# A wait ahead of two weight loads: the feed forward queries and the bias weights are fetched after the first gather

## The chip, the cores and the metric

The kernel runs on the 8 cores of one Trainium2 chip. Each core computes the output of one batch element (256 tokens). The time is device microseconds of the slowest core, the median of several executions. A core has five engines: PE (TensorE, matrix products), DVE (VectorE), ACT (ScalarE), POOL (GpSimd) and SP (SyncE, here used only to issue transfers). Each runs its own list of instructions in order and waits for the others on semaphores. Transfers are done by 16 DMA engines per core; an instruction of SP, ACT or POOL only issues them.

## The reference

A language model tower of depth 1. Cut to what matters here:

```python
h = take(embeddings, x) @ project_kernel                    # x: 8 x 256 token ids, 128 -> 256 channels
# attention, linear, 32 heads of 8
qkv = relu(layernorm(h) @ qkv_weight.T)
vk = einsum('bnhe,bnhd->bhed', [v, 1], k)
vk_q = einsum('bhed,bnhd->bnhe', vk, q)
h = h + (vk_q[..., :8] / (vk_q[..., 8:] + eps)) @ proj_weight.T + proj_bias
# feed forward part: softmax attention, 16 heads of 16, over the keys of the query's own class
q, k, v = split(layernorm(h) @ W_qkv)
sim = mean over heads of cos(q[:, 5:], g)                    # g: a guide vector
sim = (sim - sim.min()) / (sim.max() - sim.min())            # min and max over all 8 batch elements
pos = sim > 0.9
... softmax attention among pos and among the rest, then @ W_proj + b_proj
```

Because the smallest and the largest similarity are taken over all batch elements, every core computes the guided queries of all 8 of them, and everything else only for its own.

## The kernel before, in words

A core works through 8 batches (its own is number 0) of 2 tiles of 128 tokens. The weights are folded ahead of time: since the embeddings have 128 channels, `tok_kernel` is centred (its column mean taken away, which does the mean of the layer norm) and multiplied into the attention weights (`qkv_emb`), so that a batch's queries, keys and values come straight from its gathered embeddings. In the same way the feed forward queries (`fq`, 256 columns of `ffn_qkv`, and 16 columns more for the guided cosine) are folded with the token weights (`gq_emb`) and with the attention's output weights (`gq_mix`, `gq_bias`, which need `aproj_b`, the output weights with the bias as a 257th column). Most products of float32 values are made as three products of a high and a low part, named `_hi` and `_lo`.

The order of the work is written out by hand for each engine. The head, up to the first batch, is this:

- SP (lines 269 to 274) issues the token ids, the three parts of the attention weights `aqkv` (keys, values, queries, 256 KB each), `fq` (256 KB) and `aproj_b` (257 KB); then it waits for the second gather (line 276) and issues `tok`, `aproj_t`, `b_attn`, `fkv`, `fproj` and `b_ffn`.
- POOL gathers the embeddings of a batch in two transfers of 64 KB (line 337, an indirect DMA each; `gathered[b]` counts them), the first batch as soon as the ids are there, later ones between constants it builds.
- PE runs warm-up products (line 1127), the Gram matrix of the token weights, the folds of the three parts of `aqkv` (line 1295), spreads the vector g (1298), turns the first batch's embeddings (`turn_embeddings(0)`, line 1135, which waits for `gathered[0]`), and takes the mean of `fq` (line 1301, which waits for `fq_half`). Behind it in the same list stand the variance products of batch 0 (line 1155), its keys, values and queries (1163, 1170), `turn_embeddings(1)`, the folds of `fq` (1314, which needs `bias_rep` and so `aproj_b`, then 1317 and 1323) and then the variance products of batch 1, 400 columns wide (1155 again).
- DVE takes the low parts of the folds (line 700), then `halve_queries` (line 719: it adds the two halves of `fq` into `fq_half`), the low part of the first embeddings (729), `centre_queries` (723), `guided_columns` (740) and, after the first variances, `sum_guided_columns` (746) and `repeat_bias` (734, the first reader of `aproj_b`).
- ACT takes the high parts of the folds (465) and of the embeddings (461).

Of the kernel before, what the change touches and what calls it, by code (L numbers as in the profile page):

```python
# [33 lines left out]
def lm_tower(nc, x, embeddings, tok_kernel, tok_kernel_t, attn_qkv_t, attn_proj_bias, attn_proj_t, attn_bias,  # L34
             ffn_g, ffn_qkv, ffn_proj, ffn_bias, out):
    NB, S = 8, 256
    T = S // P
# [23 lines left out]
    with ExitStack() as ctx:  # L61
# [7 lines left out]
        def sem(name):  # L69
            return ctx.enter_context(nc.semaphore(name))  # L70
# [129 lines left out]
        gathered = [sem(f"gathered{b}") for b in range(NB)]  # L200
# [65 lines left out]
        @block.sync  # L266
        def _(sp):

            sp.dma_start(ids[:, :], x).then_inc(ids_in, 16)
            for (bank, cols), landed in zip(FOLDS, (ak_in, av_in, aq_in)):  # L270
                sp.dma_start(aqkv[:, :, cols],
                             attn_qkv_t[:, cols].rearrange("(k p) n -> p k n", p=P)).then_inc(landed, 16)
            sp.dma_start(fq[:, :, 0:C], ffn_qkv[:, 0:C].rearrange("(k p) n -> p k n", p=P)).then_inc(fq_in, 16)
            sp.dma_start(aproj_b[:, :, :], attn_proj_bias.rearrange("(k p) n -> p k n", p=P)).then_inc(projb_in, 16)

            sp.wait_ge(gathered[1], 16 * T)
            sp.dma_start(tok[:, :], tok_kernel).then_inc(tok_in, 16)
            sp.dma_start(aproj_t[:, :, :], attn_proj_t.rearrange("(k p) n -> p k n", p=P)).then_inc(projt_in, 16)
            sp.dma_start(b_attn[:, :], attn_bias.unsqueeze(0).to_broadcast([P, C])).then_inc(bias_in, 16)
            sp.dma_start(fkv[:, :, :], ffn_qkv[:, C:3 * C].rearrange("(k p) n -> p k n", p=P)).then_inc(fkv_in, 16)  # L280
            sp.dma_start(fproj[:, :, :], ffn_proj.rearrange("(k p) n -> p k n", p=P)).then_inc(fproj_in, 16)
            sp.dma_start(b_ffn[:, :], ffn_bias.unsqueeze(0).to_broadcast([P, C])).then_inc(bias_in, 16)


            sp.wait_ge(const_dve, 1)
            sp.dma_start(k_st[ROW_MAX:ROWS, :, :],
                         warm[0:2, 0:S].unsqueeze(1).to_broadcast([2, FH, S])).then_inc(stack_in, 16)

            def send_part(i, part):

                st = (q_st, k_st)[i]
                row = 0
                for n in RUNS:
                    slot = part if i == 0 else n - 1 - part
                    if part < n:
                        rows = st[row + slot * FD:row + (slot + 1) * FD, :, 0:S]
                        for k in range(KC):
                            sp.dma_start(rows[:, k * HH:(k + 1) * HH, :],
                                         qk_parts[:, KC * i + k, part, :]).then_inc(stack_in, 16)
                    row += n * FD  # L300

            for part, ready in enumerate((part0_ready, part1_ready, part2_ready)):
                for i in range(2):
                    sp.wait_ge(ready, i + 1)
                    send_part(i, part)


            sp.wait_ge(class_put, 2)
            for st in (q_st, k_st):
                src = st[ROW_CLASS:ROW_MAX, 0:1, 0:S].to_broadcast([2, FH - 1, S])  # L310
                sp.dma_start(st[ROW_CLASS:ROW_MAX, 1:FH, 0:S], src).then_inc(class_in, 16)


            for g in range(NG):
                sp.wait_ge(mrow_ready, g + 1)
                sp.dma_start(q_st[ROW_MAX:ROWS, g * GH:(g + 1) * GH, :],
                             mrow[:, g, :]).then_inc(mrow_in[g], 16)

            for i, t in enumerate((1, 0)):
                sp.wait_ge(last_ready, i + 1)  # L320
                sp.dma_start(out[t * P:(t + 1) * P, :], fin[:, t, :]).then_inc(out_stored, 16)
            sp.wait_ge(out_stored, 16 * T)
# [794 lines left out]
        def _(pe):  # L1117
# [257 lines left out]
            def logits_of_parts(v):  # L1375

                bank = S1_BANKS[v % len(S1_BANKS)]
                _, h = unit(v)
                if h < GH:
                    for t in range(T):  # L1380
                        mm(ps[:, bank, t * S:(t + 1) * S], q_st[0:ROW_CLASS, h, t * P:(t + 1) * P],
                           k_st[0:ROW_CLASS, h, :], start=(t == 0), stop=False)
                else:
                    for j in range(GH):
                        mm(ps[QP * j:QP * (j + 1), bank, 0:S], q_st[0:ROW_CLASS, j, NQ - WIN:NQ],
                           k_st[0:ROW_CLASS, j, :], start=True, stop=False)
# [225 lines left out]
```

## Time and profile before

| | |
|---|---|
| three runs, median (lowest to highest) | 119.91 us (119.42 to 120.58) |
| the profiled execution | 120.36 us |
| its span, from first to last instruction, slowest core | 118.6 us (cores: 115.8 to 118.6) |
| busy share on core 0: PE / DVE / ACT / POOL | 91% / 71% / 50% / 34% |
| chain that ended last: PE / DVE / DMA | 60% / 23% / 6% |
| read from memory, written | 3.94 MB, 0.26 MB |

The profile is of one execution, on the slowest core. Its chain of waits is followed back from the last instruction to what released it, step by step; what does not stand in it could have been slower without a loss. A transfer has two rows in it: the instruction that issues it, and the time until all of it has landed.

### The profile page before, as it was taken

Reading aid. Unit: us, or ns where it says so; the run is one execution under the profiler, and the core shown is the slowest. Engines: PE = TensorE matmul, PEld = TensorE weight load, DVE = VectorE, ACT = ScalarE, POOL = GpSimd, SP = SyncE. Lnnn points to the kernel's source line nnn. Section 1 sums busy time; section 2 is a strip of 40 time slices with the busy share of each in tenths; the row PEclk is TensorE's granted clock in tenths of the full one; section 3 lists DMA queues with packets and bytes.
Section 4 is the critical chain, followed back from the end, with each engine's and each line's share of the span. In section 5 each row is a group of like instructions: output and inputs, shape, how many; then the busy total and the mean of one; then the engine's idle time right before and its main releaser. Section 6 shows DMA issues by size and latency. Waiting matters only on the chain.

```text
span 118.6 us, 2569 instructions; the slowest of 8 cores (115.8 to 118.6 us)
## 1 busy us (share of the span) xinstructions
PE 107.5 (91%) x945; PEld 82.2 (69%) x945; DVE 84.7 (71%) x288; ACT 59.0 (50%) x125; POOL 40.0 (34%) x62
## 2 busy tenths in 40 slices
PE   4968999986999969999999999989979999999970
PEld 1534887874999959898898989977863355534640
DVE  4544730547666999999839889898956899927862
ACT  3132055215923759878548765842571015897210
POOL 2888740007850298328607190500000011100000
PEclk9998559999999999999999999999999999999997
DMA  2793969200110000102402433100000000000002
GB/s 60 190 252 98 178 46 258 82 0 3 44 47 3 0 3 22 30 0 69 108 6 66 110 92 93 45 0 0 0 6 0 10 0 3 7 1 0 0 3 88
DMA packets 7432, 6.00 MB, mean 51 GB/s; under 512 B 1023, under 2 KB 6908, under 8 KB 7420
## 3 DMA queue, kind: packets, MB, share of 16 engines
q1 hardware_dynamic: 6634, 4.66, 17.0%
q0 software_dynamic: 512, 1.05, 3.9%
q10 hardware_dynamic: 274, 0.13, 0.4%
q8 instruction: 7, 0.11, 0.4%
q14 instruction: 5, 0.04, 0.1%
HBM read 3.94 MB, written 0.26 MB: 35 GB/s over the span
## 4 chain that ended last, share of the span: by engine, by line
PE 60%; DVE 23%; DMA 6%; issue 3%; ACT 3%; SPq 1%; POOLq 0%; POOL 0%; DVEq 0%
PE ps L1163 7%; PE ps L1231 6%; DMA aqkv<-in_attn_qkv_t 6%; PE ps L1155 6%; PE ps L1198 4%; DVE mx L1043 4%; PE ps L1170 4%; PE ps L1448 4%; PE ps L1127 3%; PE ps L1437 3%; PE ps L1323 2%; PE ps L1471 2%; PE ps L1206 2%; PE ps L1457 2%; DVE mix_t_lo L851 2%
## 5 line engine op out<-in xcount | busy, mean ns | idle before, releaser
L337 POOL DMA_INDIRECT emb<-in_embeddings,ids x16 | 15.4, 961 | 4.8 <-issue 2.6
L381 POOL TENSOR_TENSOR gq_part<-gq_part,gq_bias 128x544 f32<-128x544 f32 x6 | 8.4, 1394 | 19.2 <-ACT gq_part L506 19.0
L513 ACT ACTIVATE kv<-ps,rs 128x512 f32<-128x512 f32 x16 | 10.5, 683 | 3.7 <-PE ps L1163 3.3
L1127 PE MATMUL ps<-warm 128*128 128x512 bf16 x29 | 10.6, 434 | 1.5 <-DVE warm L672 1.5
L1043 DVE TENSOR_REDUCE mx<-ps 128x2 f32<-128x512 f32 x16 | 10.2, 686 | 0.6 <-PE ps L1401 0.5
L650 ACT ACTIVATE ex<-ps 128x522 f32<-128x522 f32 x16 | 9.0, 603 | 1.8 <-PE ps L1437 1.7
L1198 PE MATMUL ps<-vk,q_t 128*128 128x144 f32 x64 | 9.1, 286 | 0.0
L1198 PEld LDWEIGHTS ps<-vk,q_t 128*128 128x128 f32 x64 | 8.4, 190 | 0.1
L1163 PE MATMUL ps<-qkv_emb_hi,emb_t_hi 128*128 128x512 f32 x16 | 7.5, 468 | 0.0
L1155 PE MATMUL ps<-gq_gram_hi,emb_t_hi 128*128 128x400 f32 (+1 forms) x16 | 5.8, 360 | 1.3 <-DVE emb_t_lo L729 1.0
L492 ACT ACTIVATE gq_sq<-gq 128x512 f32<-128x512 f32 x7 | 4.4, 626 | 5.1 <-DVE gq L774 4.9
L1163 PE MATMUL ps<-qkv_emb_lo,emb_t_hi 128*128 128x512 f32 x16 | 6.8, 424 | 0.0
L1163 PE MATMUL ps<-qkv_emb_hi,emb_t_lo 128*128 128x512 f32 x16 | 6.8, 423 | 0.0
L832 DVE TENSOR_SCALAR den<-ps,eps_sd 128x32 f32<-128x32 f32 x16 | 3.3, 245 | 4.7 <-PE ps L1198 4.7
L523 ACT ACTIVATE mix_t_hi<-ps 128x512 fp32r<-128x512 f32 x7 | 4.2, 598 | 4.5 <-PE ps L1206 4.5
L1127 PEld LDWEIGHTS ps<-warm 128*128 128x128 bf16 x29 | 2.9, 106 | 4.4 <-issue 1.9
L1437 PE MATMUL ps<-q_st,k_st 100*128 100x261 bf16 x32 | 5.8, 279 | 0.0
L441 POOL TENSOR_TENSOR mx<-quad,mx 128x4 f32<-128x4 f32 x3 | 0.6, 199 | 15.3 <-DVE mx L1046 15.3
L501 ACT ACTIVATE sd<-var,eps_t 128x2 f32<-128x2 f32 x8 | 2.3, 292 | 6.5 <-DVE var L787 6.5
L1155 PE MATMUL ps<-gq_gram_lo,emb_t_hi 128*128 128x400 f32 (+1 forms) x16 | 5.5, 346 | 0.0
L1170 PE MATMUL ps<-emb_t_hi,qkv_emb_hi 128*128 128x256 f32 x16 | 5.5, 345 | 0.0
L1155 PE MATMUL ps<-gq_gram_hi,emb_t_lo 128*128 128x400 f32 (+1 forms) x16 | 5.5, 343 | 0.0
(269 smaller groups left out, 301.6 us busy)
## 6 DMA issues: line engine op xcount, KB each, us to landing
aqkv<-in_attn_qkv_t SPq DMA_DIRECT2D x3, 256.0 KB, 5.0
q_st<-qk_parts SPq DMA_DIRECT2D x12, 64.0 KB
k_st<-qk_parts SPq DMA_DIRECT2D x12, 64.0 KB
fkv<-in_ffn_qkv SPq DMA_DIRECT2D x1, 512.0 KB, 8.6
aproj_b<-in_attn_proj_bias SPq DMA_DIRECT2D x1, 257.0 KB, 7.2
fq<-in_ffn_qkv SPq DMA_DIRECT2D x1, 256.0 KB, 7.0
emb<-in_embeddings,ids POOLq DMA_INDIRECT x16, 3.5
aproj_t<-in_attn_proj_t SPq DMA_DIRECT2D x1, 256.0 KB, 4.1
```

The costliest lines, as they stand in the source:

```text
L337: nc.gpsimd.indirect_dma_start(out=emb[:, n, :], out_offset=None, in_=embeddings, in_offset=bass.IndirectOffsetOnAxis(ap=ids[:, n:n + 1].b ...
L381: nc.gpsimd.tensor_tensor(gq_part[:, b % 3, :, :], gq_part[:, b % 3, :, :], gq_bias[:, :].unsqueeze(1).to_broadcast([P, T, GW]), ALU.add). ...
L513: nc.scalar.activation(kv[:, t, :, :, 0:QP].rearrange("p k j c -> p (k j) c"), ps[:, BK + t, :].rearrange("p (k c) -> p k c", c=QP), ACT.R ...
L650: nc.scalar.activation(ex[g % 2][:, h % GH, :, :], ps[:, bank:bank + T, 0:NQ], ACT.Exp).then_inc(ex_ready, 1)
L1043: nc.vector.tensor_reduce(mx[:, g, i:T * GH:GH], ps[:, bank, :].rearrange("p (t q) -> p t q", t=T), axis=AX.X, op=ALU.max).then_inc(max_re ...
L1127: mm(ps[:, bank, :], warm[:, 0:P], warm[:, :], start=True, stop=True)
L1155: ins = mm(ps[:, BD + t, cols], emb_tile(b, t, e), gq_gram[w][:, cols], start=(e + w == 0), stop=(e == 1))
L1163: ins = mm(ps[:, BK + t, :], emb_tile(b, t, e), qkv_emb[w][:, C:3 * C], start=(e + w == 0), stop=(e == 1))
L1170: ins = mm(ps[:, BQ, m * S:(m + 1) * S], qkv_emb[w][:, m * P:(m + 1) * P], emb_t[e][:, b, :], start=(e + w == 0), stop=(e == 1))
L1198: ins = mm(ps[:, BN + t, k * (P + AH):(k + 1) * (P + AH)], q1_t[:, k, t * P:(t + 1) * P], vk[:, k, :], start=True, stop=True)
L1231: ins = mm(ps[:, BD + t, 0:GW], mix_t[e][:, k, t * P:(t + 1) * P], gq_mix[w][:, k, :], start=(b > 0 and e + w + k == 0), stop=(e == 1 and ...
L1437: ins = mm(ps[:, BL + T * (h % 2) + t, 0:NQ], k_st[:, h, t * P:(t + 1) * P], q_st[:, h, :], start=True, stop=True)
```

## The change

One wait is added to SP's list, on the two transfers of the first gather:

```diff
             for (bank, cols), landed in zip(FOLDS, (ak_in, av_in, aq_in)):
                 sp.dma_start(aqkv[:, :, cols],
                              attn_qkv_t[:, cols].rearrange("(k p) n -> p k n", p=P)).then_inc(landed, 16)
+            sp.wait_ge(gathered[0], 16 * T)
             sp.dma_start(fq[:, :, 0:C], ffn_qkv[:, 0:C].rearrange("(k p) n -> p k n", p=P)).then_inc(fq_in, 16)
             sp.dma_start(aproj_b[:, :, :], attn_proj_bias.rearrange("(k p) n -> p k n", p=P)).then_inc(projb_in, 16)
```

`T` is 2, so the wait is over when both tiles of batch 0 have landed. The lists of the other engines are as they were. SP's list from the attention weights on, before the change:

```order
L271 DMA aqkv<-in_attn_qkv_t 128x2x256 x3
L273 DMA fq<-in_ffn_qkv 128x2x256
L274 DMA aproj_b<-in_attn_proj_bias 128x2x257
L277 DMA tok<-in_tok_kernel 128x256 [waits gathered1]
L278 DMA aproj_t<-in_attn_proj_t 128x2x256
```

and with it (line numbers are one higher from here on):

```order
L271 DMA aqkv<-in_attn_qkv_t 128x2x256 x3
L274 DMA fq<-in_ffn_qkv 128x2x256 [waits gathered0]
L275 DMA aproj_b<-in_attn_proj_bias 128x2x257
L278 DMA tok<-in_tok_kernel 128x256 [waits gathered1]
L279 DMA aproj_t<-in_attn_proj_t 128x2x256
```

The two loads keep their place in the list and now stand behind a wait.

## Rows read from the trace of the kernel before

**Rows 1.** The page, 40 slices of core 0's span: granted clock, tenths.
```profile
PEclk9998559999999999999999999999999999999997
```
**Rows 2.** Span and mean granted clock of three cores.
```profile
core 0: 118.6 us, clock 0.964
core 1: 116.3 us, clock 0.993
...
core 4: 117.4 us, clock 1.000
```
**Rows 3.** Chain of waits of core 0: start us, us, what.
```profile
2.23 6.91 DMA aqkv<-in_attn_qkv_t
...
24.06 1.35 PE ps L1155 x6
```
**Rows 4.** Core 0 in order of time: start, us, engine, line, [idle before].
```profile
2.75 0.47 SPq L273 DMA_DIRECT2D fq<-in_ffn_qkv  x1
3.26 0.47 SPq L274 DMA_DIRECT2D aproj_b<-in_attn_proj_bias  x1
4.50 0.94 POOL L337 DMA_INDIRECT emb<-in_embeddings,ids  x1 [0.30 <-issue]
9.19 1.13 PE L1295 MATMUL ps<-aqkv,tok_t 128*128 128x256 f32 x4 [1.34 <-DMA aqkv<-in_attn_qkv_t]
10.88 0.48 PE L1135 MATMUL ps<-ident,emb 128*128 128x128 f32 x2
11.12 0.41 DVE L719 TENSOR_TENSOR fq_half<-fq 128x256 f32<-128x256 f32 x1
11.17 0.34 SPq L277 DMA_DIRECT2D tok<-in_tok_kernel  x1
12.39 0.53 PE L1155 MATMUL ps<-gq_gram_hi,emb_t_hi 128*128 128x128 f32 x1
12.54 0.43 SPq L280 DMA_DIRECT2D fkv<-in_ffn_qkv  x1
```
**Rows 5.** Core 0's transfers: KB, median us to landing; then line 337, gathers one and four.
```profile
fkv<-in_ffn_qkv SPq DMA_DIRECT2D x1, 512.0 KB, 8.6
aproj_b<-in_attn_proj_bias SPq DMA_DIRECT2D x1, 257.0 KB, 7.2
fq<-in_ffn_qkv SPq DMA_DIRECT2D x1, 256.0 KB, 7.0
emb<-in_embeddings,ids POOLq DMA_INDIRECT x16, 3.5
aproj_t<-in_attn_proj_t SPq DMA_DIRECT2D x1, 256.0 KB, 4.1
...
tok<-in_tok_kernel SPq DMA_DIRECT2D x1, 128.0 KB, 2.7
...
DMA to landing us min/median/max: 6.3/6.3/6.3
...
L337 POOL DMA_INDIRECT emb<-in_embeddings,ids x2: 944/946/949, 14.4 to 15.7; - x2
...
DMA to landing us min/median/max: 6.8/7.0/7.1
```
**Rows 6.** Core 1 in order of time, columns as in rows 4.
```profile
8.70 1.13 PE L1295 MATMUL ps<-aqkv,tok_t 128*128 128x256 f32 x4 [0.20 <-DMA aqkv<-in_attn_qkv_t]
...
10.62 0.42 DVE L719 TENSOR_TENSOR fq_half<-fq 128x256 f32<-128x256 f32 x1
...
11.53 0.42 DVE L729 TENSOR_TENSOR emb_t_lo<-ps,emb_t_hi 128x256 fp32r<-128x256 f32 x1 [0.49 <-ACT emb_t_hi L461]
...
12.10 0.30 PE L1155 MATMUL ps<-gq_gram_hi,emb_t_hi 128*128 128x128 f32 x1 [0.31 <-DVE emb_t_lo L729]
...
15.44 0.28 DVE L734 COPY bias_rep<-aproj_b 128x256 f32<-128x256 f32 x1
...
21.86 0.42 PE L1155 MATMUL ps<-gq_gram_hi,emb_t_hi 128*128 128x400 f32 x1 [0.36 <-DVE gq_mix_lo L756]
```

## The prediction

> **What bounds the kernel now.** I read the page first. The profiled execution took 120.36 us, its span 118.6 us, so 1.76 us lie around the span; the three timed runs have a median of 119.91 us (119.42 to 120.58), and the profiled one lies 0.45 us above it. The page's strip of granted clocks [rows 1] shows full speed nearly everywhere but two slices near half speed, the fifth and sixth, about 11.9 to 17.8 us. The table of cores [rows 2] says that the slowest core is core 0, with 118.6 us and a mean clock of 0.964, that core 1 beside it needs 116.3 us, and that core 4, whose clock never fell, needs 117.4 us.
>
> The chain of waits of core 0 [rows 3] says what the opening consists of: until 9.14 us it is the third part of the attention weights (issued at 2.23, 6.91 us on its way), then the fold on TensorE, ScalarE, VectorE, and then the half sum of the feed forward queries, fq_half, and on TensorE the mean of them. So fq stands directly on the path as an operand, but it does not set the time: issued at 2.75 [rows 4] and 7.0 us on its way [rows 5] it lands at 9.75, 1.37 us before VectorE gets to it at 11.12 [rows 4].
>
> From the first variance product (12.39 us, [rows 4]) on the chain is engine work with short hand-overs, and I find no transfer in it until the output. So what is lost at the head is not regained: core 1 reaches the 400-column variance products at 21.86 [rows 6], core 0 at 24.06 [rows 3], 2.2 us later, and the spans differ by 2.3 us.
>
> **The change, part by part.** Two transfers, of 256 and 257 KB, leave the head of SP's queue and are issued when both halves of the first gather have landed. No instruction of another engine moves.
>
> *When the gather lands now.* Its second half is issued at 4.50 [rows 4] and takes 6.3 us [rows 5]: 10.80 us. The transposes that wait for it start at 10.88 [rows 4], so 0.08 us pass from landing to start. The median over the 16 gathers is 3.5 us [rows 5]. The first one is slow because of what stands ahead of it: aproj_b, issued at 3.26 and 7.2 us on its way, lands at 10.46, 0.34 us before it. The fourth gather repeats this: issued at 14.4 and 15.7, it takes up to 7.1 us behind fkv, issued at 12.54 and landing 8.6 us later, at 21.1 [rows 4, 5]. I read from both that a gather lands when the transfers issued before it have landed.
>
> *When it lands then.* Only the attention weights stand ahead of it. They land at 9.14; I leave that time alone, because fq and aproj_b come behind them. With the same 0.34 us behind the last transfer the gather lands at 9.48, 1.3 us earlier than now. The bounds: as fast as the median gather, 4.50 + 3.5 = 8.0; not earlier at all, 10.80.
>
> The Trainium skill, "DMA: Bandwidth & Descriptors", section on queues, rings and completion order, says that each DMA engine takes turns between the queue rows that have work, packet by packet. By that rule a gather, which uses another queue than SP's transfers, would not stand behind them, and taking them away would move it little; these rows look otherwise, since the gather of 64 KB needs 6.3 us. What it would give if it held is the first rival below.
>
> *How long fq is then on its way.* The trace shows no 256 KB transfer that starts on idle DMA engines. Nearest below is tok, half as large, issued at 11.17 when everything before it has landed: 2.7 us. Nearest above is aproj_t, the same size, issued right behind tok: 4.1 us [rows 4, 5]. Between fq's landing (9.75) and aproj_b's (10.46) 0.71 us pass for 257 KB, so the second 128 KB are worth 0.35 us, and I take 2.7 + 0.35 = 3.05 us, near the lower end because nothing but the second gather (128 KB) is then in flight.
>
> The same page of the Trainium skill, section on the anatomy of one DMA, gives a fit of 2.0 us plus the bytes at 436 GB/s; for 262 KB that is an estimate of 2.6 us. With it fq would land 0.45 us earlier than I say, and the sum would be that much smaller.
>
> *What waits for it.* On core 0 fq lands at 9.48 + 0.08 + 3.05 = 12.61, and fq_half starts then instead of at 11.12: 1.49 us later. VectorE's queue is in program order, so the low part of the first embeddings (L729) waits behind fq_half, and on TensorE the variance products stand behind the mean of fq; both ways lead through fq_half, and nothing can pass it. A little comes back: L729 on core 1 sat idle 0.49 us for ScalarE [rows 6], and ScalarE will be done by then. Of the 1.48 us from fq_half to the first variance product on core 1 I take off 0.3, of the 1.27 us on core 0 (11.12 to 12.39) 0.1. Core 0: +1.4. Core 1: weights landed at about 8.6 (TensorE starts on them at 8.70, [rows 6]), fq at 8.6 + 0.34 + 0.08 + 3.05 = 12.07 against 10.62, less 0.3: +1.15. I take +1.3 us for the path.
>
> *aproj_b.* Issued about 0.5 us behind fq and landing 0.7 us after it, near 13.3 us. Its one reader at the head, bias_rep, runs at 15.44 on core 1 [rows 6] and 1 us later after the change. Cost 0, cover 3 us; without the cover it would stop the guided products at L1314.
>
> *SP's queue behind the wait.* Ids and attention weights are ahead. Behind it stands tok, which waits for the second gather anyway and starts at 11.17; SP is through with the two new issues at 9.56 + 1.0 = 10.6, so tok does not move unless the gather lands past 10.1. Its first reader, the conversion to w_tok, stands in ScalarE's program behind the 400-column products (21.86 us on core 1), and nothing else of that queue is read earlier. Cost 0.
>
> *The clock.* TensorE now has an idle stretch of 1.34 us before 9.19 on core 0, and its granted clock is at 1.2 of 2.4 GHz in the two slices after it [rows 1, 4]. From the first variance product to the 400-column products core 0 needs 24.06 - 12.39 = 11.67 us, core 1 at full clock 21.86 - 12.10 = 9.76 us: such a stretch costs 1.9 us. After the change TensorE idles on every core between the transposes, which begin at 10.88 [rows 4] or earlier, and the mean of fq at about 13.1, over a microsecond more than now. That can bring a low clock to cores that had none: bounds 0 and 1.9 us. For the slowest core, which pays it already, and which would spend part of the stretch idle, I take +0.2.
>
> **Sum:** 1.3 + 0.2 = +1.5 us. From the profiled execution's 120.36 that is 121.9; from the median of the runs shown, 121.4 us, which I forecast (+1.25%). With the ends of the terms for this case (+0.8 to +2.6): 120.7 to 122.5.
>
> **The rivals.**
> *The gather does not come earlier (15%).* The two queues share the engines in turns, and the first gather is late for a reason of its own, such as being first. Against it: the fourth gather is late too, behind fkv. For it: the page's rule. fq is then issued at 10.88 and lands at 13.9, 2.8 us after 11.12, less 0.1: 119.91 + 2.7 = 122.6 us.
> *The gather lands early enough (17%).* It lands at 8.0, and with tok's 2.7 us fq lands at 10.8, before 11.12; no wait appears, and the time stays at 119.9 us. For it: the median gather. Against it: the attention weights, 768 KB, are still ahead of it.
> *Faster: the head of the path is relieved (10%).* The attention weights' last part lands earlier, because slow packets of them no longer share DMA engines with 513 KB more; the 1.34 us of idle TensorE before 9.19 vanish, and with them the low clock on core 0. That would be worth up to 1.34 + 1.9 us there, but then core 4 (117.4) is the slowest, so 118.6 - 117.4 = 1.2 us: 118.7 us. It decides only if fq also lands before VectorE asks for it, for which the gather must have landed by about 7.9 us; with the issue of its second half ending near 5.4 this is possible but early.
> *My forecast (58%).*
>
> **How the numbers follow.** A measurement of this kernel can tell about 1% (1.2 us) from no change; the line to slower is at 121.1. Of my own case about two thirds lie above it (0.38) and one third within (0.20); the first rival is slower (0.15), the second is the same (0.17), the third is faster (0.10). Sum: slower 0.53, same 0.37, faster 0.10. The range from 119.4 to 122.9 us holds my case, most of the first rival and the second; it leaves out the faster one and the far ends.
>
> **What the changed profile would show.** The chain of waits of the slowest core has a piece "DMA fq" ending at 12 to 13 us, and fq_half waits for it by 1 to 1.6 us. The first gather lands between 9 and 9.6 us, fq takes 2.7 to 3.5 us, bias_rep waits for nothing of SP, and from fq_half on every row is later by the same amount. More cores than now show a low clock in the first 20 us. The forecast is wrong if fq_half starts without a wait for a transfer, if the gather still lands past 10.4, or if the attention weights land more than 0.5 us earlier than now.

## The result, and the profile after

| | before | after |
|---|---|---|
| median of 6 runs (lowest to highest) | 119.78 us (119.4 to 120.58) | 122.51 us (122.2 to 124.19) |
| the profiled execution | 120.36 us | 122.48 us |
| span of the slowest core (all cores) | 118.6 us (115.8 to 118.6) | 120.7 us (116.3 to 120.7) |

The ratio is 1.0198 (95% interval 1.015 to 1.0247): about 2% slower, 2.7 us by the medians and 2.4 by the ratio. Forecast were 121.4 us (119.4 to 122.9) and slower with a chance of 0.53. The ratios go by fast executions alone, and since in many executions of the later runs two or more cores, at times all eight, ran at a clock near 0.81 and took about 130 us, I compare beside them (where too few are left, instead, and then no time is given) the mean span of the steady cores, those with a mean granted clock above 0.95. By that measure the change costs 2.2 us: 119.10 us (48 core spans) against 116.93 (114, of before in the first experiments). Those two were not measured side by side; where they were (below), it was 1.3 us.

The page of after, on core 1, now the slowest. Granted clock in 40 slices, and the share of DMA:

```profile
span 120.7 us, 2569 instructions; the slowest of 8 cores (116.3 to 120.7 us)
...
PEclk9999558999999999999999999999999999999999
DMA  2666895000101000101601344200000000000002
```

Against [rows 1] the strip looks unchanged, which misleads: it is another core's. On core 1 the mean clock was 0.993 before [rows 2]. The table of cores of after:

```profile
core 0: 119.5 us, clock 0.971
core 1: 120.7 us, clock 0.972
core 2: 119.1 us, clock 0.984
core 3: 120.7 us, clock 0.961
core 4: 117.8 us, clock 0.998
core 5: 119.5 us, clock 0.966
core 6: 118.8 us, clock 0.986
core 7: 116.3 us, clock 1.000
```

The chain of waits of core 1 (start us, us, what) answers to [rows 3]:

```profile
2.70 6.65 issue
9.35 2.64 DMA fq<-in_ffn_qkv
...
12.18 0.44 DVE fq_half L720
...
12.66 1.22 PE ps L1302 x2
...
25.20 1.35 PE ps L1156 x6
```

The attention weights have left the path. The chain now sits 6.65 us in SP's wait for the gather ("issue"), then 2.64 us in fq, and from there goes on as before. The same core in order of time, columns as in [rows 4] and comparable with [rows 6]:

```profile
7.38 1.59 PEld L1296 LDWEIGHTS ps<-aqkv,tok_t 128*128 128x128 f32 x8 [0.33 <-DMA aqkv<-in_attn_qkv_t]
...
9.35 0.37 SPq L274 DMA_DIRECT2D fq<-in_ffn_qkv  x1
9.76 0.47 SPq L275 DMA_DIRECT2D aproj_b<-in_attn_proj_bias  x1
...
10.84 0.34 SPq L278 DMA_DIRECT2D tok<-in_tok_kernel  x1
...
12.18 0.43 DVE L720 TENSOR_TENSOR fq_half<-fq 128x256 f32<-128x256 f32 x1 [1.86 <-DMA fq<-in_ffn_qkv]
12.52 0.42 DVE L730 TENSOR_TENSOR emb_t_lo<-ps,emb_t_hi 128x256 fp32r<-128x256 f32 x1
...
12.66 1.22 PE L1302 MATMUL ps<-fq_half,mean_c 128*128 128x256 f32 x2 [1.56 <-DVE fq_half L720]
...
17.11 0.28 DVE L735 COPY bias_rep<-aproj_b 128x256 f32<-128x256 f32 x1
...
25.20 0.42 PE L1156 MATMUL ps<-gq_gram_hi,emb_t_hi 128*128 128x400 f32 x1 [0.37 <-DVE gq_mix_lo L757]
```

fq_half waits 1.86 us for fq and starts 1.56 us later than in [rows 6] (12.18 against 10.62). The 400-column products start 3.34 us later (25.20 against 21.86). The 1.8 us between those two numbers arise behind the wait, with no transfer in sight. The windows of core 1 show why (stretch, its length, then busy time and count of PE, PEld, DVE, ACT, POOL; granted clock; DMA share; GB/s):

```profile
10.00:12.40 2.40, 1.06 (x4) 0.49 (x4) 0.54 (x2) 0.38 (x1) 1.97 (x4) 0.99 0.93 220
12.40:19.20 6.80, 6.54 (x22) 5.68 (x23) 3.59 (x13) 1.67 (x3) 3.79 (x10) 0.50 0.92 241
19.20:21.00 1.80, 1.80 (x10) 1.35 (x8) 0.00 (x0) 0.67 (x2) 0.00 (x0) 1.00 0.38 68
```

TensorE is busy 1.06 of 2.40 us while fq is on its way, and then works 6.8 us at a granted clock of 0.50, that is 1.2 of 2.4 GHz. In the same stretch core 7 of the same execution was granted full clock:

```profile
12.40:19.20 6.80, 6.34 (x64) 5.07 (x63) 3.74 (x14) 3.13 (x7) 3.38 (x8) 1.00 0.78 217
```

and there fq was least late, as its rows in order of time show:

```profile
8.08 0.37 SPq L274 DMA_DIRECT2D fq<-in_ffn_qkv  x1
...
11.07 0.45 DVE L720 TENSOR_TENSOR fq_half<-fq 128x256 f32<-128x256 f32 x1 [0.76 <-DMA fq<-in_ffn_qkv]
```

Its 400-column products begin at 21.88 and its span is 116.3 us, no longer than a core of before. A low clock in this part of the head was granted to cores 0, 6 and 7 of before and to cores 0, 1, 2, 3, 5 and 6 of after. The one execution is no exception: over all six of after, 83% of the cores have a mean clock below 0.99, while in the later runs of before 24 to 32% of the steady cores do. The length of the stall does not decide it alone. Core 4 of after kept full clock although its TensorE stood still for longer than that of core 0, whose clock fell:

```profile
11.64 1.22 PE L1302 MATMUL ps<-fq_half,mean_c 128*128 128x256 f32 x2 [1.34 <-DVE fq_half L720]
```

```profile
13.11 0.70 PE L1302 MATMUL ps<-fq_half,mean_c 128*128 128x256 f32 x2 [1.70 <-DVE fq_half L720]
```

The first row is core 0's, the second core 4's. What else they differ in is open.

Over the 8 cores of each profiled execution the medians are (start times in us):

| | fq issued | fq_half starts | its wait for fq | first 400-column product |
|---|---|---|---|---|
| before | 2.74 | 10.60 | 0 | 21.92 |
| after | 8.73 | 12.14 (11.07 to 12.78) | 1.96 (0.76 to 2.55) | 24.23 |

So +1.5 us at fq_half and +2.3 at the products.

Single cores, though, are not to be compared by their spans across the two executions. From the first 400-column product to the end, cores 0 to 3 take 94.4 to 94.6 us before and 95.4 to 95.5 after; cores 4 to 7 take 95.4 to 95.8 before and 94.4 to 94.5 after. One half of the chip is 1 us slower behind the head, and it is the other half in the other execution; why is open. Means over all eight cores are free of it: the first 400-column product moves from 22.13 to 24.11, +2.0 us, and the span from 117.1 to 119.1, +1.9. The loss arises in the head.

The experiments ask how much of the 2.7 us is the lateness of fq itself and how much the clock, and which of the two held transfers matters.

### The profile page after: what moved, and what is told of

It reads as the page before. It is cut to its first block, busy times and chain, and to the rows that moved or that the text cites. A ratio compares the mean times of both kernels' runs of the same rounds, so it can differ in the third digit from the quotient of the medians.

```text
span 120.7 us, 2569 instructions; the slowest of 8 cores (116.3 to 120.7 us)
## 1 busy us (share of the span) xinstructions
PE 108.4 (90%) x945; PEld 82.4 (68%) x945; DVE 84.4 (70%) x288; ACT 59.2 (49%) x125; POOL 40.3 (33%) x62
## 4 chain that ended last, share of the span: by engine, by line
PE 57%; DVE 23%; issue 9%; ACT 4%; DMA 2%; SPq 1%; another core or an unknown queue 0%; POOLq 0%; POOL 0%; DVEq 0%
PE ps L1164 7%; PE ps L1156 6%; PE ps L1232 5%; PE ps L1171 4%; PE ps L1199 4%; DVE mx L1044 4%; PE ps L1449 4%; PE ps L1128 3%; PE ps L1438 3%; DMA fq<-in_ffn_qkv 2%; PE ps L1324 2%; PE ps L1472 2%; PE ps L1207 2%; PE ps L1458 2%; DVE mix_t_lo L852 2%
## 5 line engine op out<-in xcount | busy, mean ns | idle before, releaser
L442 POOL TENSOR_TENSOR mx<-quad,mx 128x4 f32<-128x4 f32 x3 | 0.6, 200 | 15.4 <-DVE mx L1047 15.4
L520 ACT ACTIVATE q_t<-ps 128x512 f32<-128x512 f32 x8 | 4.7, 593 | 1.5 <-PE ps L1171 1.4
```

## The experiments

Spans below are means over the steady cores, with their number; the spans of one execution are not independent of each other, so differences of 0.2 us between them are small. fq_half and the 400-column products are medians over the 8 cores of one profiled execution. Where a diff leaves lines out, "..." marks it.

### The lateness without a low clock: warm-up products in the gap

The change, plus eight products that touch nothing the kernel uses, in TensorE's list ahead of the mean of fq:

```diff
             sp.wait_ge(gathered[0], 16 * T)
 ...
+            keep_warm(8, BD + 1)
             pe.wait_ge(halved, 2)
```

> The changed kernel, with eight warm-up products (128x512, bf16) on TensorE between the transposes of the first embeddings and its wait for fq_half. Theory A (the late fq costs twice: the path is longer by about 1.3 us, and the idle TensorE brings a low granted clock worth up to 1.9 us to most cores): the fill keeps the clock up between 12 and 19 us on nearly every core, fq_half is as late as in the changed kernel, and the time falls from 122.5 to 120.6 us (119.9 to 121.2), still over the kernel before. Theory B (the low clock between 12 and 19 us has nothing to do with TensorE's wait, but comes with the transfers): the clock still falls there, and the time stays at 122.5 us or grows by the fill.

Two times, 120.39 and 122.74 us, are too few for a ratio; the mean span was 118.07 us (34). The same kernel was run again later:

> The changed kernel with eight warm-up products in TensorE's wait, once more beside the kernel before. Theory A: 120.6 us (120.0 to 121.2), undisturbed cores 118.0 us on the mean, 1.1 us over those of before, none with a low clock between 11 and 19 us. Theory B: 122.5 us.

121.55 us beside 119.69, ratio 1.014 (1.0091 to 1.019), above the 120.0 to 121.2 that was expected; mean span 117.97 (46). The intervals of this and of the change overlap, so the times by themselves do not separate them. The spans, 117.97 and 118.07, lie 1.1 us above those of before beside them (116.85 and 116.93); they are 1.1 us below the first 48 of the change (119.10) and only 0.2 to 0.3 below its 16 later ones (118.26, below). Core 1 of the second run, in order of time:

```profile
11.14 1.89 PE L1128 MATMUL ps<-warm 128*128 128x512 bf16 x8
...
11.99 0.42 DVE L720 TENSOR_TENSOR fq_half<-fq 128x256 f32<-128x256 f32 x1 [1.47 <-DMA fq<-in_ffn_qkv]
...
12.87 0.59 PE L1303 MATMUL ps<-fq_half,mean_c 128*128 128x256 f32 x2
...
23.06 0.42 PE L1156 MATMUL ps<-gq_gram_hi,emb_t_hi 128*128 128x400 f32 x1 [0.37 <-DVE gq_mix_lo L757]
```

and a window of it:

```profile
12.00:19.00 7.00, 6.49 (x35) 4.94 (x33) 3.73 (x13) 2.37 (x5) 3.72 (x9) 1.00 0.89 91
```

Core 1 still waits 1.47 us for fq, and fq_half is only 0.19 us earlier than in the change, but the products begin 2.1 us earlier: at full clock the distance from fq_half to them is 11.07 us, in the change it was 13.02. No core of either run had a low clock in the head. The medians say the same: fq_half at 11.71 and 11.96, products at 22.65 and 22.82, +0.7 to +0.9 over before instead of +2.3. The products are not free: on core 1 they run until 13.03, and the mean of fq starts at 12.87 although fq_half was done at 12.41. What the lateness costs by itself is then at most about 1.1 us of span, this delay included. The rest is the clock: 1.1 us against the first spans of the change (119.10 - 118.0), 0.3 against the later ones. The two profiled executions of before and after give a third value that depends on no other run. From fq_half to the first 400-column product cores 4 and 7 of after, at full clock, need 10.8 us, the other six 11.6 to 13.2; in before the five at full clock need 11.1 to 11.2, the other three 11.6 to 12.9. Spread over eight cores the low clock costs 1.3 us after and 0.4 before, 0.9 us more, by an estimate from these rows; the other 1.1 of the 2.0 us are the lateness (1.5 us, less the 0.4 by which the stretch behind it shrinks).

### The lateness without the moved transfers

All transfers as before; VectorE is held back by seven small additions ahead of fq_half:

```diff
             dve.wait_ge(fq_in, 16)
+            for i in range(7):
+                nc.vector.tensor_tensor(late[:, i, :], zeros[:, :], ones[:, :], ALU.add)
```

> The kernel before, its transfers as they were, with seven additions of 128x128 on VectorE ahead of fq_half, some 1.5 us. Theory A: this is the whole harm of the change, so the time is that of the changed kernel, 122.3 us (121.5 to 123.2), with a low clock between 11 and 19 us on five cores or more. Theory B: without the moved transfers only the delay is left, 119.8 + 1.3 = 121.1 us or less, and no more cores with a low clock than before (three).

Three times, 121.17 to 122.21 us, ratio 1.0119 (1.0005 to 1.0234); mean span 118.43 (54). fq_half started at 11.64, 1.04 later than before (1.5 were meant), and cores 0 to 5, the steady ones, all had a low clock in the head. Core 1 of it, the row and the window:

```profile
11.65 0.42 DVE L722 TENSOR_TENSOR fq_half<-fq 128x256 f32<-128x256 f32 x1
```

```profile
12.00:19.00 7.00, 6.88 (x30) 5.68 (x30) 3.70 (x13) 2.24 (x5) 4.64 (x11) 0.76 0.95 116
```

Then the same with the eight warm-up products:

> The kernel before with the VectorE delay of some 1.5 us ahead of fq_half and, on TensorE, eight warm-up products in the idle stretch that the delay makes. Theory A: the delay stays, the low clock goes: 120.5 us (119.9 to 121.2), one core or none with a low clock between 11 and 19 us, and the mean span of undisturbed cores lies about 1 us under that with the delay alone (118.4 us). Theory B (the clock is not a matter of this idle stretch): the mean span stays at 118.4 us.

One time, 121.01 us; mean span 117.74 (30). None of the six steady cores of the profiled execution had a low clock in the head. So a late fq_half alone makes the kernel slower, clock and all, without any transfer moved: that is the mechanism. The sizes fit roughly: 1.04 us of lateness gave 1.5 us of span, the change's 1.54 gave 1.3 to 2.2. The clock's share is 0.7 us here (118.43 - 117.74, or +1.5 against +0.8 over the spans of before beside each).

### The change again, and fq held back less

The change itself, beside before:

> The changed kernel itself, beside the next three on one chip. All theories: 122.5 us (122.0 to 123.0), five cores or more with a low clock between 11 and 19 us.

The mean span was 118.26 (16) against 116.96 (34), +1.3 us, with few spans. I take from it that 1.3 to 2.2 us of span is what the change costs, not the 2.2 alone.

Both loads held back only until the keys' part of the attention weights has landed:

```diff
+            sp.wait_ge(ak_in, 16)
             sp.dma_start(fq[:, :, 0:C], ...)
```

> Both transfers wait for the first part of the attention weights (the keys) instead of for the gather: they are issued near 6 us. Theory A, that fq's landing against VectorE's need decides: fq lands near 9.3 us, before VectorE comes to it at 9.7 to 10.5 us, the attention weights keep their earlier landing, and the time is at or under that of before, 119.2 us (118.2 to 120.5). Rival: any wait in SP's list here costs, because the DMA engines run dry in between: fq_half waits for fq and the time is 120.5 to 121.5 us.

Mean span 117.20 (32) beside 116.93. fq was issued at 5.41 instead of 2.74 and was there in time: fq_half started at 10.12, 0.5 us earlier than in before, and waited for fq on core 7 only (0.28 us). So a wait ahead of fq makes next to no stall up to that point, and it brings nothing either. The 0.27 us between the means come from which cores are in them: 26 of the 32 spans are of cores 0 to 3, the slower half on that chip, and half by half the means are 117.38 and 116.40 against 117.33 and 116.38.

### Which of the two transfers

aproj_b goes out at its old time, only fq waits:

```diff
+            sp.dma_start(aproj_b[:, :, :], ...)
+            sp.wait_ge(gathered[0], 16 * T)
             sp.dma_start(fq[:, :, 0:C], ...)
-            sp.dma_start(aproj_b[:, :, :], ...)
```

> The other part of the change alone: fq behind the wait for the first gather, aproj_b ahead of it. Theory A, that fq alone carries the harm: aproj_b takes part of what the change had freed, so the gather lands at 9 to 10 us and fq at 12 to 13, fq_half waits 1.5 to 2.5 us, and the time is that of the change or a little more, 122.5 us (121.8 to 123.5). Rival: the harm comes from both transfers together being issued late, then this gives about half of it, 121.1 us.

Mean span 119.26 (16) beside 116.96, +2.3 us. fq was issued at 9.04 (median), 0.3 us later than in the change, and fq_half waited 1.98 us for it, as in the change (1.96). On core 1:

```profile
9.12 0.37 SPq L275 DMA_DIRECT2D fq<-in_ffn_qkv  x1
...
12.04 0.42 DVE L720 TENSOR_TENSOR fq_half<-fq 128x256 f32<-128x256 f32 x1 [1.98 <-DMA fq<-in_ffn_qkv]
```

The other half: fq at its old time, only aproj_b waits.

```diff
             sp.dma_start(fq[:, :, 0:C], ...)
+            sp.wait_ge(gathered[0], 16 * T)
             sp.dma_start(aproj_b[:, :, :], ...)
```

> One part of the change alone: aproj_b is issued behind the wait for the first gather, fq stays ahead of it. Theory A: fq lands in time (before 10.5 us), aproj_b lands near 13 us, two microseconds before bias_rep wants it, and the last part of the attention weights lands 0.3 to 0.8 us earlier; time 119.5 us (118.6 to 120.4), same as before or a little faster. Rival: aproj_b on its own is late and stops the guided products, then bias_rep waits for a transfer and the time is over 121 us.

> Only aproj_b behind the wait, no warm-up products, once more. Theory A (both the earlier weights and the fills carry the gain of the version that was faster, 119.25 against 119.69 us): 119.5 us, ratio 0.998, its undisturbed cores 116.76 us on the mean, with a low clock in the head on one core in five. Theory B (moving aproj_b alone carries it): 119.25 us, ratio 0.996. Theory C (the fills carry it): 119.7 us, ratio 1.000.

Ratios 0.9991 (0.9899 to 1.0082) and 0.9994 (0.9955 to 1.0033); mean spans 116.76 (78) and 116.66 (92) beside 116.93 and 116.83. No measurable difference, and the second interval does not tell the three theories apart. Core 1 of the first of the two:

```profile
9.22 0.37 SPq L275 DMA_DIRECT2D aproj_b<-in_attn_proj_bias  x1
...
10.10 0.45 DVE L720 TENSOR_TENSOR fq_half<-fq 128x256 f32<-128x256 f32 x1
...
14.62 0.32 DVE L735 COPY bias_rep<-aproj_b 128x256 f32<-128x256 f32 x1
...
21.08 0.42 PE L1156 MATMUL ps<-gq_gram_hi,emb_t_hi 128*128 128x400 f32 x1 [0.36 <-DVE gq_mix_lo L757]
```

fq_half waits for nothing and bias_rep neither. So the whole loss hangs on fq; aproj_b late costs nothing, as its reader is far. With it held back alone, fq_half comes 0.5 (first run) and 0.8 us earlier (second) and the 400-column products 0.5 and 0.9, yet only 0.17 us of mean span come out. One reason lies in the comparison: the three profiled executions themselves have mean spans of 117.1 (before), 116.75 and 116.3 us, so much of what the head gains does reach the end there, and the one of before, with three low clocks in the head, lies 0.2 us above the mean of before's other runs. A part goes to low clocks that come later. Core 1 of the second run in one window:

```profile
92.00:95.50 3.50, 3.50 (x20) 1.61 (x16) 2.26 (x5) 0.38 (x1) 0.60 (x3) 0.59 0.00 0
```

and core 2 in the same:

```profile
92.00:95.50 3.50, 3.50 (x28) 1.76 (x27) 3.44 (x7) 0.38 (x1) 1.04 (x6) 1.00 0.00 1
```

Core 1 does 20 products where core 2 does 28. That accounts for the cores that show it (one late in each of the two profiled executions), not for the others.

### Can the freed queue be turned into a gain

aproj_b held back as above, and five warm-up products where TensorE waits in the head: one each ahead of the second and the third fold of aqkv, two ahead of the spread of g, one ahead of the mean of fq:

```diff
             sp.dma_start(fq[:, :, 0:C], ...)
+            sp.wait_ge(gathered[0], 16 * T)
             sp.dma_start(aproj_b[:, :, :], ...)
 ...
+                keep_warm((0, 1, 1)[i], BX)
 ...
+            keep_warm(2, BX)
 ...
+            keep_warm(1, BD + 1)
```

> A version meant to beat both: only aproj_b behind the wait, and warm-up products at full clock (1 and 1 ahead of the second and third fold, 2 ahead of the product that spreads g, 1 ahead of the mean of fq; some 0.22 us each) where TensorE idles in the head. Theory A (a low clock on the slowest core costs up to 1.9 us and idle stretches bring it): no core with a low clock between 11 and 19 us, 118.9 us (118.2 to 119.6). Theory B (the fills cost what they take, or the clock falls for another reason): 119.8 us or more.

Mean span 116.63 (26). Run again:

> The version with only aproj_b behind the wait and five warm-up products in the head, once more, for a time of undisturbed executions. Theory A: 118.9 us (118.2 to 119.6) against 119.8 of the kernel before; its undisturbed cores had a mean span of 116.63 us against 116.96. Theory B (the fills gain nothing over aproj_b alone): 119.6 us.

119.25 us beside 119.69, ratio 0.9964 (0.9936 to 0.9992), mean span 116.64 (92) against 116.85 (184). Its control has before's transfers and seven warm-up products, two and three ahead of the second and the third fold, two ahead of the mean of fq:

```diff
+                keep_warm((0, 2, 3)[i], BX)
 ...
+            keep_warm(2, BD + 1)
```

> The kernel before with its transfers as they were, and warm-up products alone: 2 and 3 ahead of the second and third fold, 2 ahead of the mean of fq. Theory A (a low clock in the head comes from TensorE's idle stretches while it waits for the attention weights): no core with a low clock between 11 and 19 us, the mean span of undisturbed cores a little under that of before (116.9), 116.7 us, and the time 119.2 us (118.6 to 119.8). Theory B: the products stand in the way of the third fold when the weights are there, by up to 0.7 us: 120.2 us.

119.76 us, ratio 1.0009 (0.9984 to 1.0034), mean span 116.94 (96). The share of steady cores with a mean clock below 0.99 fell from 0.27 to 0.12 and 0.06, so the products do what they are for, but in the control they bring nothing: 119.2 us was hoped for, and fq_half starts at 10.79 instead of 10.60. The version with both is the best seen, by 0.36%, less than the 118.9 us that was hoped for, and its interval overlaps that of aproj_b held back alone.

## Why the prediction was right or wrong

**Right: fq becomes the operand that is late, and nothing passes it.** The chain of after has the piece "DMA fq" ending at 11.99, and fq_half waits 0.76 to 2.55 us on the eight cores, in the median 1.96 (said: 1 to 1.6, too little for most). For core 1 the absolute time was close, 12.18 against 12.07 said. That the median moved by 1.54 and that 1.49 was said for core 0 is luck: core 0 itself moved by 0.04. The additions on VectorE show that this lateness alone does it.

**Right: aproj_b, tok.** bias_rep waits for nothing of SP; aproj_b alone held back gives 0.9991 and 0.9994. tok is issued at 11.05 in the median, 10.97 before.

**Missed on core 0: when the gather lands. Right: how long fq takes.** I put the gather at 9.48 on core 0 and fq at 3.05 us. fq is issued at 7.98 on core 0, 1.6 us earlier than said, and at 8.73 in the median (7.98 to 9.35), so my window of 9 to 9.6 held few cores. From the issue of fq to the start of fq_half six cores take 2.8 to 3.2 us, as said, core 4 takes 3.9 and core 6 takes 4.4. My picture that a gather lands when everything issued before it has landed is only roughly right: with aproj_b still ahead of it, it landed 0.3 us later, and by that picture it should have been much more.

The rival by which the gather would not come earlier fell. Its second half took 6.3 us on core 0 before (issued at 4.50, landed at 10.80) and takes 3.8 after (4.17 to 7.97); on core 1 it was 5.8 us before (issued at 4.63) and is 4.4 after. The rule of the Trainium skill, "DMA: Bandwidth & Descriptors", section on queues, rings and completion order (the engines take turns between queues), was taken to speak for that rival. What the traces of this case show is that the consequence drawn from it, little movement, did not come when 513 KB of another queue were held back; how the engines take their turns they do not show. The fit on the same page of the Trainium skill, section on the anatomy of one DMA, of 2.0 us plus the bytes at 436 GB/s, is for transfers that GpSimd issues, while fq is issued by SP. The estimate of 2.6 us that the prediction took from it is near the 2.64 us from issue to landing that core 1's chain shows, and 1.8 us below the 4.4 of core 6.

**Missed, by the failure condition that I named myself: the attention weights.** I left them at 9.14 on core 0 because fq and aproj_b "come behind them". After the change the third fold starts early there:

```profile
7.57 0.73 PEld L1296 LDWEIGHTS ps<-aqkv,tok_t 128*128 128x128 f32 x4 [0.27 <-DMA aqkv<-in_attn_qkv_t]
...
11.16 0.42 DVE L720 TENSOR_TENSOR fq_half<-fq 128x256 f32<-128x256 f32 x1 [1.58 <-DMA fq<-in_ffn_qkv]
```

That is 1.6 us earlier than the 9.19 of [rows 4]: with 513 KB fewer behind them in the queue, the weights were there sooner. It is the first half of my third rival. It brought nothing, for the reason stated there: fq would have to be there as well. The step "core 0: +1.4" failed with it: on core 0 fq_half starts 11.16 against 11.12 and the 400-column products 24.08 against 24.06, not late at all, and the low clock is still there in full. The 0.9 us by which its span grew all arise behind the head. The lateness showed on the cores that had none before, and the slowest core became another one.

**Mis-sized: the clock.** I wrote +0.2 us, for "the slowest core, which pays it already". It does, but the others now pay it too: six of eight cores instead of three, and one core's worth is then decisive, since the time is that of the slowest. Measured with the warm-up products: 1.1 us of mean span by the first spans of the change (119.10 against 118.0) but 0.3 by the later ones (118.26), 0.7 us in the pair with the additions; the executions' own times say 122.51 against 121.55, and the rows of the profiled pair 0.9. The cores of the change by their own clock tell it as well: 117.22 us at 0.995 or more (6 spans), 118.77 between 0.98 and 0.995 (18), 119.81 below (24); before has 116.64, 116.96 and 117.64 in these classes. In after all cores have a late fq and most a low clock, so this split alone would not separate the two.

**The sum.** Said: path 1.3, clock 0.2, sum 1.5. Measured: 1.3 to 2.2 us of span and 2.4 to 2.7 us of time, of which the path 1.1 (span) to 1.9 us (time, ratio 1.014, the warm-up products' own cost included), the clock 0.3 to 1.1 (four of the five values are 0.7 or more). The path term stands; what is missing is most of the clock, which I had bounded by 0 and 1.9 us and taken from the low end. The range held the time because it took in the upper ends of the terms (122.5, just under the 122.51 measured) and the first rival (122.6), not because the likeliest case was sized right.

**Open.** How much of the cost is the clock, within 0.3 to 1.1 us; why of two cores with like stalls one keeps its clock; why one half of the chip is 1 us slower behind the head; why fq takes 2.64 us on one core and 4.4 us on another; why so little of what holding back aproj_b alone gains in the head is left in the means.

## What to carry to other kernels

Here holding two loads back until a gather had landed shortened the gather (by 2.5 us on core 0, 1.4 on core 1) and the load of the weights ahead of it (by up to 1.6 us), but this pays only if the held load's own first reader is further away than that load then takes; here aproj_b (reader at 15.4 us) could go and fq (reader at 10.6) could not. Cost a new stall on TensorE twice, once as the wait and once as the clock after it, and cost that for all cores and not for the one that is slowest now: the time is a maximum, and a loss that one core already pays is still new on the others. If a stall cannot be removed, a few idle products in it are a cheap test of whether the clock is part of the loss; they must end before the stall does, or their own time is counted as well.

## What the runs showed of the hardware

- After an idle stretch of TensorE around 10 to 12.4 us (1.06 of 2.40 us busy) its granted clock was 0.50 for the next 6.8 us on core 1; with eight products of 128x512 bf16 in the gap it was 1.00 on the same core with an only slightly shorter wait (1.47 against 1.86 us). Behind a stall of 1.70 us core 4 had full clock, behind one of 1.34 us core 0 had 0.50.
- The third part of the attention weights was ready 1.6 us earlier on core 0 when the 513 KB behind it in the same queue were held back, and the first gather, in another queue, took 3.8 us instead of 6.3.
- The cores of one execution with the same program differ by 1.4 us in when fq is issued behind the gather (7.98 to 9.35) and by 1.8 us in what a 256 KB transfer takes (2.64 to 4.4).
- From the first 400-column product on, the four cores of one half of the chip needed 94.4 to 94.6 us and those of the other 95.4 to 95.8, and which half was the slower changed between the two profiled executions.
